# Softmax sums gathered by heads through DMA, and a new schedule of the jobs beside attention

## The edit

- `norm_staged` and `oT`, eight and two jobs a batch, are gone for the halves that are followed by another unit. The last half of the last batch keeps its own path.
- The ones in `v_cur` fill eight columns instead of one, so the sum of a head stands on eight rows of the bank.
- After each unit, eight DMAs (eight partitions by 2 KB each) bring values and sums of its four heads to `gathered`: partition `8*head + d`, one plane for the values, one for the sums.
- `divide` inverts 128 x 512 sums on VectorE (before 128 x 64), and GpSimd multiplies 128 x 512 straight into `oT`.
- `v`, `wo_staged` and `ffn2_staged` use `by_columns`: four matmuls of 32 output rows in place of one of 128.
- The jobs stand in other steps, and a product is halved wherever the first step of its pair has no TensorE job and it isn't among the first two tiles of a unit (the first four in the first unit of all), in place of the table `HALVED`.

```diff
     "last_saved": {},
-    "norm_staged": {"score": 1},
+    "gather": {"gathered": 16 * 2 * GH},
     "divide": {"recip": 1, "o_tok": 1},
...
     "warm_beside": {},
-    "oT": {"score": 1},
     "wo_staged": {"score": 1, "wo_added": 1},
...
 MAX_AT = 16
-HALVED = {0: (4, 5, 7), 1: (4, 5, 7), 2: (5, 7), 3: (5, 7), 4: (5, 7), 5: (4, 5, 6, 7), 6: (4, 5, 7), 7: (3, 4, 5, 7)}
+PE_JOBS = ("q", "ac", "bd_staged", "k", "kbias", "v", "wo_staged", "x1T", "ffn1", "ffn2_staged", "norm_most")
...
-def tail_jobs(half, spaced):
-
-    jobs = {(0, 0): [("resid", half)], (0, 9): [("divide", half)], (1, 0): [("oT", half)], (1, 4): [("wo_staged", half)],
-            (1, 6): [("wo_stats", half)], (1, 7): [("stats1", half)], (2, 0): [("x1T", half)],
-            (3, 13 if spaced else 7): [("stats2", half)], (3, 15 if spaced else 13): [("store_out", half)]}
-    for pair, at in enumerate((4, 6)):
-        jobs[0, at] = [("norm_staged", (half, 2 * pair)), ("norm_staged", (half, 2 * pair + 1))]
-    for n, at in enumerate((2, 4, 6, 12 if spaced else 8)):
-        jobs[2, at] = [("ffn1", (half, n))]
-    for t, at in enumerate((0, 2, 4, 12 if spaced else 6)):
-        jobs[3, at] = [("ffn2_staged", (half, t))]
+def tail_jobs(half, late):
+
+
+    if late:
+        at = {"wo": (1, 4), "stats": (1, 6), "x1T": (2, 0), "ffn1": ((2, 4), (2, 8), (2, 10), (2, 12)),
+              "ffn2": ((3, 0), (3, 4), (3, 8), (3, 12))}
+    else:
+        at = {"wo": (0, 12), "stats": (0, 14), "x1T": (1, 8), "ffn1": ((1, 10), (1, 12), (1, 14), (2, 0)),
+              "ffn2": ((2, 4), (2, 8), (2, 10), (2, 12))}
+    u, s = at["stats"]
+    v, r = at["ffn2"][-1]
+    jobs = {(0, 0): [("resid", half)], (0, 1): [("gather", (half, GROUPS - 1))], (0, 10 if late else 9): [("divide", half)],
+            at["wo"]: [("wo_staged", half)], (u, s): [("wo_stats", half)], (u, s + 1): [("stats1", half)],
+            at["x1T"]: [("x1T", half)], (v, r + 1): [("stats2", half)], (v, r + 3): [("store_out", half)]}
+    for n in range(FC):
+        jobs[at["ffn1"][n]] = [("ffn1", (half, n))]
+        jobs[at["ffn2"][n]] = [("ffn2_staged", (half, n))]
     return jobs
...
-PROJECT = {(0, 0): [("x_load", 0)], (0, 12): [("q", 0)],
-           (1, 2): [("q", 1)], (1, 6): [("ac", 0)], (1, 9): [("split", 0)], (1, 12): [("ac", 1)],
-           (2, 12): [("bd_staged", 0)], (3, 8): [("bd_staged", 1)], (3, 12): [("k", 0)], (4, 0): [("k", 1)], (4, 2): [("k", 2)],
-           (4, 8): [("k", 3)], (4, 10): [("split", 1)], (4, 12): [("kbias", 0)], (4, 13): [("split", 2)],
-           (4, 15): [("store", 0), ("store_kb", 0)], (5, 2): [("v", 0)], (5, 6): [("v", 1)], (5, 12): [("store", 1)],
-           (6, 12): [("store", 2)], (7, 12): [("store", 3)]}
+PROJECT = {(0, 0): [("x_load", 0)], (0, 8): [("q", 0)], (0, 10): [("q", 1)], (0, 14): [("ac", 0)],
+           (1, 0): [("ac", 1)], (1, 8): [("bd_staged", 0)], (1, 9): [("split", 0)], (1, 12): [("bd_staged", 1)],
+           (3, 10): [("k", 0)], (4, 0): [("k", 1)], (4, 4): [("k", 2)], (4, 8): [("k", 3)], (4, 10): [("split", 1)],
+           (4, 12): [("kbias", 0)], (4, 13): [("split", 2)], (4, 15): [("store", 0), ("store_kb", 0)],
+           (5, 0): [("v", 0)], (5, 8): [("v", 1)], (5, 12): [("store", 1)], (6, 12): [("store", 2)], (7, 12): [("store", 3)]}
 PROJECT_FIRST = [("q", 0), ("ac", 0), ("split_first", (0, 0)), ("prepare", 0), ("bd", 0), ("ac", 1), ("bd", 1), ("k", 0),
...
                 jobs += [("load", -1), ("load_kb", -1), ("stage_v", -1)]
+            if s == 1 and u % GROUPS and (u < GROUPS or project_next):
+                jobs.append(("gather", divmod(u - 1, GROUPS)))
             if tail_before:
-                jobs += tail_jobs(1, False).get((u, s), [])
+                jobs += tail_jobs(1, True).get((u, s), [])
             jobs += tail_jobs(0, project_next).get((u - GROUPS, s), [])
...
             product = divmod(u * TILES + c - 1, TILES) if any_before else None
-            halved = product and c in HALVED[u]
+            if not part:
+                free = not any(kind in PE_JOBS for kind, _ in jobs) and c >= (2 if tail_before or u else TILES // 2)
+            halved = product and free
             pv = product if part else None
...
         attn = sb("attn", [P, 2, GROUPS, HALF], F32)
-        o_raw = sb("o_raw", [P, HT, H, HD + 1], F32)
+        gathered = sb("gathered", [P, 2, HALF], F32)
         wo_raw = sb("wo_raw", [P, HT, D], F32)
...
                             at = i * HALF + t * P
-                            mm = nc.tensor.matmul(bank[:, t, :], xT[:, at:at + P], W("wvT"), start=True, stop=True)
+                            mm = by_columns(bank[:, t, :], P, xT[:, at:at + P], W("wvT"))
                         mm.then_inc(S["score_filled"], 1)
...
                         mm.then_inc(S["row_filled"], 1)
-                    elif kind == "norm_staged":
-                        half, t = i
-                        wait(pe, S["attn_saved"], seg.after("saved", GROUPS - 1 if half == 0 else -1))
-                        bank = by_tile(score_slot((kind, i)))
-                        for g in range(GROUPS):
-                            mm = nc.tensor.transpose(bank[:, g, :], attn[:, half, g, t * P:(t + 1) * P], W("ident"))
-                        mm.then_inc(S["score_filled"], 1)
                     elif kind == "warm_beside":
...
                             nc.tensor.matmul(pv_bank[:], zeros[:, 0:P], zeros[:], start=True, stop=True)
-                    elif kind == "oT":
-                        wait(pe, S["o_divided"], seg.after("o_tok", ("divide", i)))
-                        bank = score_slot((kind, i))
-                        for t in range(HT):
-                            mm = nc.tensor.transpose(bank[:, t * P:(t + 1) * P], o_tok[:, t, :], W("ident"))
-                        mm.then_inc(S["score_filled"], 1)
                     elif kind == "oT_piece":
...
                     elif kind == "wo_staged":
-                        wait(pe, S["score_read"], seg.after("score", ("oT", i)))
+                        wait(pe, S["o_divided"], seg.after("o_tok", ("divide", i)))
                         bank = by_tile(score_slot((kind, i)))
                         for t in range(HT):
-                            mm = nc.tensor.matmul(bank[:, t, :], oT[:, t * P:(t + 1) * P], W("woT"),
-                                                  start=True, stop=True)
+                            mm = by_columns(bank[:, t, :], P, oT[:, t * P:(t + 1) * P], W("woT"))
                         mm.then_inc(S["score_filled"], 1)
...
                         for c in range(FC):
-                            mm = nc.tensor.matmul(bank[:, 0:D], hid[:, c, t * P:(t + 1) * P], W("w2", c * P, P),
-                                                  start=(c == 0), stop=(c == FC - 1))
+                            mm = by_columns(bank[:, 0:D], P, hid[:, c, t * P:(t + 1) * P], W("w2", c * P, P),
+                                            start=(c == 0), stop=(c == FC - 1))
                         mm.then_inc(S["score_filled"], 1)
...
                                              ACT.Identity).then_inc(S["score_read"], 1)
-                    elif kind == "norm_staged":
-                        bank = filled((kind, i))
-                        heads = bank.rearrange("p (h r) -> p h r", r=VW)
-                        nc.scalar.activation(o_raw[:, i[1]], heads[:, :, 0:HD + 1],
-                                             ACT.Identity).then_inc(S["score_read"], 1)
                     elif kind == "last_saved":
...
                         nc.scalar.activation(y_raw[:, i[1], :], bank[:, 0:D], ACT.Identity).then_inc(S["score_read"], 1)
-                    elif kind == "oT":
-                        bank = filled((kind, i))
-                        nc.scalar.activation(oT[:], bank[:], ACT.Identity).then_inc(S["score_read"], 1)
                     elif kind == "x1T":
...
                     elif kind == "divide":
-                        dve.wait_ge(S["score_read"], seg.after("score", ("norm_staged", (i, HT - 1))))
-                        nc.vector.reciprocal(recip[:], o_raw[:, :, :, HD]).then_inc(S["sums_inverted"], 1)
+                        dve.wait_ge(S["gathered"], seg.after("gathered", ("gather", (i, GROUPS - 1))))
+                        nc.vector.reciprocal(gathered[:, 1, :], gathered[:, 1, :]).then_inc(S["sums_inverted"], 1)
                     elif kind == "wo_stats":
...
                         alone(pool)
-                        nc.gpsimd.tensor_tensor(o_tok[:].rearrange("p t (h d) -> p t h d", d=HD), o_raw[:, :, :, 0:HD],
-                                                recip[:].unsqueeze(3).broadcast_to([P, HT, H, HD]),
+                        nc.gpsimd.tensor_tensor(oT[:], gathered[:, 0, :], gathered[:, 1, :],
                                                 ALU.mult).then_inc(S["o_divided"], 1)
...
             pool.wait_ge(S["v_zeroed"], 1)
```

(19 more changed lines are left out.)

## What the kernel has to compute

```python
# B, T, D, H = 4, 1024, 128, 16; HD = 8 values a head; all float32
split = lambda y: y.reshape(B, T, H, HD).transpose(0, 2, 1, 3)
q, k, v = (split(x @ W.T + b) for W, b in ((Wq, bq), (Wk, bk), (Wv, bv)))
q_stp, k3, v3 = q @ Wqs.T + bqs, k @ Wks.T + bks, v @ Wvs.T + bvs      # 3 values a head
scores = (einsum('bhqd,bhkd->bhqk', q, k)
          + einsum('bhqc,bhkc->bhqk', q_stp, cross(k3, v3))) * temp
o = einsum('bhqk,bhkd->bhqd', softmax(scores), v)
x = layernorm(x + o.transpose(0, 2, 1, 3).reshape(B, T, D) @ Wo.T + bo)
x = layernorm(x + relu(x @ W1 + b1) @ W2 + b2)                          # 128 -> 512 -> 128
```

## The kernel as it stood

| | us |
|---|---|
| median of 3 runs | 789.66 (789.31 to 790.18) |
| the profiled execution's own time | 791.15 |
| its span in the trace | 789.3 |
| TensorE matmuls busy | 753.4 (95%) |
| VectorE busy | 650.3 (82%) |
| ScalarE busy | 645.2 (82%) |
| GpSimd busy | 218.9 (28%) |
| chain that ended last | TensorE 80%, VectorE 11%, issue 3%, ScalarE 3%, DMA 2% |

### Its profile

The page is one execution under the profiler, slowest core; times in us unless marked ns, Lnnn a source line. Parts: engine busy times, 40 slices in busy tenths (PEclk is TensorE's granted clock), DMA queues, the critical chain, the costliest instruction groups (busy, mean ns, idle before and its releaser), DMA issues.

```text
span 789.3 us, 17626 instructions
## 1 busy us (share of the span) xinstructions
PE 753.4 (95%) x6286; PEld 224.7 (28%) x6289; DVE 650.3 (82%) x702; ACT 645.2 (82%) x1265; POOL 218.9 (28%) x344
## 2 busy tenths in 40 slices
PE   8499999999999999999999999999999999999996
PEld 3012222232222223332232223233232223222334
DVE  6688999789898888889888988889898988989214
ACT  4016999899988998889988998899988898888972
POOL 3300211063131432354123341354014220313032
PEclk9569999999999999999999999999999999999999
DMA  3626000034334000124344000124334000100000
GB/s 127 137 43 152 3 3 3 18 76 94 68 65 99 4 1 5 30 51 91 77 82 101 3 3 3 31 45 90 73 65 103 2 4 4 30 4 3 4 27 15
DMA packets 29512, 36.20 MB, mean 46 GB/s; under 512 B 8081, under 2 KB 18193, under 8 KB 29425
## 3 DMA queue, kind: packets, MB, share of 16 engines
q1 hardware_dynamic: 29424, 35.08, 20.5%
HBM read 18.94 MB, written 16.12 MB: 44 GB/s over the span
## 4 chain that ended last, share of the span: by engine, by line
PE 80%; DVE 11%; issue 3%; ACT 3%; DMA 2%; SPq 0%; DVEq 0%; POOLq 0%; POOL 0%; ACTq 0%
PE pv_bank L513 29%; PE score_bank L476 28%; DVE neg_max L971 9%; PE score_bank L522 7%; PE score_bank L683 4%; PE row_bank L495 3%; ACT probs L815 2%; PE score_bank L606 2%; PE pv_bank L616 1%; PE score_bank L664 1%; DMA stacked_max<-max_row 1%; PE score_bank L573 1%; DVE stats L852 1%; PE pv_bank L712 0%; PE score_bank L646 0%
## 5 line engine op out<-in xcount | busy, mean ns | idle before, releaser
L971 DVE TENSOR_REDUCE neg_max<-row_bank 128x1 f32<-128x1024 f32 x512 | 606.6, 1218 | 89.6 <-PE row_bank L495 85.4
L815 ACT ACTIVATE probs<-score_bank 128x512 f32<-128x512 f32 x1024 | 551.4, 597 | 71.2 <-issue 50.5
L495 PE MATMUL row_bank<-k_op,q_op 51*128 51x512 bf16 x1024 | 318.6, 391 | 16.9 <-DMA k_op<-stacked_kb 8.2
L476 PE MATMUL score_bank<-q_op,k_op 54*128 54x512 bf16 x1024 | 311.3, 382 | 6.9 <-ACT probs L815 4.7
L513 PE MATMUL pv_bank<-probs,v_cur 128*32 128x256 f32 (+1 forms) x2776 | 291.2, 491 | 0.9
L476 PEld LDWEIGHTS score_bank<-q_op,k_op 54*128 54x128 bf16 x1024 | 66.9, 93 | 291.7 <-ACT probs L815 254.8
L513 PEld LDWEIGHTS pv_bank<-probs,v_cur 128*32 128x32 f32 x2776 | 54.7, 108 | 130.1 <-issue 79.4
L1044 POOL CAST max_parts<-neg_max 128x16 bf16<-128x16 f32 x32 | 6.3, 198 | 257.7 <-DVE neg_max L971 257.7
L495 PEld LDWEIGHTS row_bank<-k_op,q_op 51*128 51x128 bf16 x1024 | 64.7, 94 | 44.2 <-DVE neg_max L971 33.2
L1085 POOL TENSOR_TENSOR pre_ln<-y_raw,x_b 128x128 f32<-128x128 f32 x28 | 12.9, 461 | 116.2 <-ACT y_raw L795 116.2
L764 ACT ACTIVATE max_row<-pv_bank 128x128 bf16<-128x128 f32 x32 | 9.1, 283 | 31.2 <-PE pv_bank L578 31.2
(11 more groups left out here) (134 smaller groups left out, 428.4 us busy)
## 6 DMA issues: line engine op xcount, KB each, us to landing
k_op<-stacked_k SPq DMA_DIRECT2D x32, 192.0 KB
q_op<-stacked_q SPq DMA_DIRECT2D x30, 192.0 KB
stacked_q<-q_parts SPq DMA_DIRECT2D x15, 192.0 KB, 2.3
stacked_k<-k_parts SPq DMA_DIRECT2D x15, 192.0 KB, 3.0
xT<-x_t SPq DMA_DIRECT2D x4, 512.0 KB, 6.3
resid_in<-x SPq DMA_DIRECT2D x8, 256.0 KB, 3.0
stacked_q<-q_parts SPq DMA_DIRECT2D x15, 128.0 KB, 2.7
stacked_k<-k_parts SPq DMA_DIRECT2D x15, 128.0 KB, 3.1
```

The lines of the kernel that those rows point to most:

```text
L476: nc.tensor.matmul(bank[:], k_op[rows, 2 * g + pair, c * P:(c + 1) * P], q_op[rows, 2 * g + pair, qh * HALF:(qh + 1) * HALF], start=True, ...
L495: mm = nc.tensor.matmul(half_of(bank, kh), q_op[r:r + KB, 2 * g + pair, q0:q0 + P], half_of(k_op[r:r + KB, 2 * g + pair], kh), start=True, ...
L815: nc.scalar.activation(probs[:, c % PROBS_RING, hh, :], bank[:], ACT.Exp).then_inc(S["score_read"], 1)
L971: nc.vector.tensor_reduce(neg_max[:, unit % 2, hh, t:t + 1], bank[:], AX_X, ALU.max, negate=True).then_inc(S["row_read"], 1)
```

## Forecast, written ahead of the run

The prediction took TensorE to bound the kernel, with VectorE at 87% the next limit. Gains of 16 + 3 + 2 us minus a 13 us stall made 8 us less, 782 us, with a range of 771 to 793.

## Measured

Change in run time: +2.2%.

The changed kernel takes 806.22 us (median of 4 runs, 804.23 to 810.14) against 789.5 us before. The ratio is 1.0216, with a 95% interval of 1.0189 to 1.0243: slower by 17 us.

The account below looks back on a forecast made before the run.

Parts of the forecast that it names:

- a stall of about 1.8 us a half, 13 us in all: At each of seven reciprocals, TensorE runs two tiles ahead, then stalls about 1.8 us, 13 us in all.
- the 21 us of gain: Over the kernel: 16 us from removed transposes, 3 from the column form, 2 from better spacing of jobs.
- The forecast's own way to the other side: Row banks already full at each reciprocal: 3.5 us seven times, 25 us, stalls TensorE; 794 us. Slower by over 0.2%: 0.17.
- VectorE's reciprocal is dear: On VectorE, a reciprocal element costs over 6 ns, so 512 take 3.3 to 4.3 us, seven times.
- The gain of the removed jobs, 16 us: Transposes leaving TensorE over seven halves bring back about 70% of their time, 16 us.
- 3 for the column form: On TensorE, some 40 jobs of `v`, `wo` and feed-forward's second part save 0.09 us each, 3 us.
- 2 for spacing: Better spacing of the jobs may give 2 us more.
- 22.4 us of transposes: Removed from TensorE: bank transposes, 18.0 us, and those back, 4.4 us; 3.2 us a half over seven halves.
- The share of 70%: About 70% of removed TensorE time returns, 16 us; some steps shrink below VectorE's 1.2 us row maximum.
- The DMAs are small, lie on no engine's path: The added DMAs are small, lie on no engine's path and have eight steps to land; no cost counted.

## Review

### Why the prediction was wrong

**Forecast: 8 us faster. Measured: 17 us slower.** The main cause is the reciprocal of 128 x 512 sums. It holds VectorE for 3.34 us without a break, seven times. With it cut to 128 x 64 and all else kept the kernel took 783.5 us, 22.7 us less than the 806.2 us of the change, and faster than the 789.98 us of before. With all 512 columns inverted in eight pieces, spread over eight steps after the rows had landed, it took 788.4 us, though VectorE's reciprocals took 29.6 us then, and 23.4 us in one block.

**The step that failed: "a stall of about 1.8 us a half, 13 us in all", as the whole price of the reciprocal.** Its length was forecast rightly (3.3 to 4.3 us; 3.34 us), and the stall nearly so. TensorE did run ahead by two row tiles and then stood for 1.67 to 2.72 us, 15.2 us over the seven, instead of 13. What the forecast put at nothing is the clock behind the stall. After five of the seven stops the granted clock was 0.62 to 0.66 over the next 4.5 us, and the same score matmul went from 0.39 to 0.60 us. In the seven units with a division TensorE's matmuls were busy for 154.3 us, and for 145.2 us with the reciprocal cut, though they were the same in number. So the seven units were 23.8 us longer, from about 15.2 us of waits for VectorE and 9.1 us of slower matmuls. The medians of the whole kernel differ by 22.7 us, 3.2 us for each of the seven halves.

The Trainium skill describes such a loss in "TensorE: Matmul & The Clock Gate", section "HAM oscillation — how this bites in real kernels": there a matmul kernel waits for a DMA, is throttled back to 1.2 GHz, and pays for the wait and for the slow start behind it. This trace agrees in the effect (0.64 granted on average over the 4.8 us behind the first stop), with shorter waits, and for VectorE.

**How the miss adds up.** The kernel took 24.2 us more than the 782 us forecast. The reciprocal cost 22.7 us instead of 13, which is 9.7 us of it; the gains were 10.2 us instead of 21, which is 10.8 us; and the early query projection, which the forecast didn't have, cost 3.75 us. The reciprocal decides the sign: at its true price it eats even the 21 us of gain that were forecast. The forecast's own way to the other side, both row banks full when the reciprocal starts and 25 us of stall, ended at 794 us, 12 us too low, because it held the same gains. Its 25 us lie close to the 22.7 us by luck: the banks weren't full, and the stall was 15.2 us.

**That VectorE's reciprocal is dear** was read rightly from two rows of before. From 64 to 512 columns it grew by (3342 - 543) / 448 = 6.2 ns a column, where the row maximum takes 1217 / 1024 = 1.2 ns. The Trainium skill, in "VectorE: DVE Perf Modes", section "First, the fixed hardware budget", calls the reciprocal an iterative divide on two slices of the pipe. No run here shows that inside.

**The gain of the removed jobs, 16 us, plus 3 for the column form and 2 for spacing: half of it came, the second step that failed.** With the reciprocal cut and the one early wait removed the kernel took 779.8 us, 10.2 us less than before, where the sum of gains said 21. TensorE's work shrank by 21.5 us. The forecast counted 22.4 us of transposes, which did go, and the column form gave 2.6 us; but more products with the values are halved now, and they took 2.2 us more (293.4 against 291.2 us). In the batch in the middle it fell by 6.6 us and the batch by 2.15 us; TensorE there waited 3.3 us for the exponentials (0.5 before) and 1.9 us for a DMA of the maxima (none before). The share of 70% was too high. VectorE was at 87% and ScalarE at 90% of that batch before the change, and waits for them began well before their own sum was reached.

**The column form: right.** The three kinds of job that got it took 46.7 us (30.3 + 8.8 + 7.6) instead of 49.3 us (32.2 + 9.0 + 8.1), 2.6 us less, forecast 3.

**Not in the forecast: the new places in the first batch.** The query projection stood at step 8, before `xT` had been loaded, and TensorE waited 3.05 us. With it late in the first batch alone the kernel took 803.6 us, 2.6 us less; but the runs of the two overlap. Beside the cut reciprocal the same move was worth 3.75 us (783.51 to 779.76), and there they don't.

**"The DMAs are small, lie on no engine's path": not quite, though no cost in time is shown.** The eight DMAs of a unit occupy SyncE for 5.4 us and delay what stands behind them. With the cut reciprocal and the late projection TensorE waited 6.8 us in all for the DMA of the maxima, and 1.6 us with two of the eight DMAs; but in the changed kernel, with all eight, it waited only 1.7 us. The time hardly moved: 778.3 against 779.8 us, within the spread of the runs. With the reciprocal in pieces placed two steps too early, VectorE waited 9.8 us for the gathered rows. The Trainium skill, in "DMA: Bandwidth & Descriptors", section "Issuing engines are not separate DMA queues", calls the time to start a DMA "usually small relative to the DMA itself". Here it isn't: one takes SyncE 0.62 us, and the last of a group had landed 1.4 us after its issue ended (244.46 to 245.85 us in the profile of that kernel).

What stays open: why two of the seven stops weren't followed by the slower clock, and what the stops alone would cost. The split into 15.2 and 9.1 us is read from one profile of each kernel, and no run here holds the clock up across a stop.

### What to carry to other kernels

An instruction's price isn't its share of the engine's busy time but how long it holds the engine at a stretch, against the depth of the rings before it: with two banks, 3.3 us in one piece cost 3.2 us each, and the same work in eight pieces of 0.54 us almost nothing in five units of seven. Count what the stop does to the clock beside the stop itself: here 9.1 us on 15.2 us. When a rearrangement multiplies the elements of an operation by eight to save work elsewhere, look first at whether it is one of the slow ones, and spread it, after its input has landed. And where the engines next to the busiest one are near 90% themselves, count on much less than what is taken off it: here 21.5 us less of TensorE's work gave 10.2 us.

### What the runs showed of the hardware

- A pause of TensorE of 2.2 us, with 2.31 us busy in 4.5 us, was followed by a granted clock of 1.2 GHz. The length of the pause doesn't decide it: of two pauses of 1.67 us one was followed by the slow clock (0.65 over 4.5 us) and one not (1.00), and one of 2.57 us wasn't either. The same wait for `xT` of 3.0 us was followed by 0.60 over 6 us in one kernel and by 1.00 in another. This may be why the runs of the changed kernel spread wider (804.2 to 810.1 us, before 789.3 to 790.2).
- Four matmuls of 32 output rows and 128 columns in float32 together took no longer than one of 128 rows: 1.08 us for a whole job of 32 such instructions (30.3 us / 28), against 1.15 us (32.2 us / 28) for 8 wide ones.
- A DMA of eight partitions by 2 KB takes SyncE 0.62 us to issue (5.42 us for eight), longer than the 0.38 to 0.43 us of one that moves 192 KB.
